# Routing stage: the low halves of ten weight chunks move from VectorE to GpSimd, with the scaling done once on ScalarE

## The diff under test

ScalarE now scales a chunk in place in the staging buffer (float32), waits for its own result, and rounds that into the high half. GpSimd subtracts the high half from the scaled chunk, writes the low half, and thereby frees the buffer. VectorE makes no low half in this stage. The same numbers are computed.

```diff
             @block.sync (unchanged)
                 for c in range(CHUNKS):
                     after(sp, wlo_ok, c - 1)
                     sp.dma_start(staged(w[:, c % 2, :], ...), expert_chunk(...)).then_inc(w_in[c % 2], 16)

+            @block.gpsimd
+            def _(pool):
+                for c in range(CHUNKS):
+                    pool.wait_ge(whi_ok, c + 1)
+                    nc.gpsimd.tensor_tensor(low_of(G, FIRST_CHUNKS + c), w[:, c % 2, :], high_of(G, FIRST_CHUNKS + c),
+                                            ALU.subtract).then_inc(wlo_ok, 1)
+
             @block.scalar
                 def weights(c):
                     act.wait_ge(w_in[c % 2], 16 * (c // 2 + 1))
-                    nc.scalar.activation(high_of(G, FIRST_CHUNKS + c), w[:, c % 2, :], ACT.Copy, scale=WSCALE).then_inc(whi_ok, 1)
+                    nc.scalar.activation(w[:, c % 2, :], w[:, c % 2, :], ACT.Copy, scale=WSCALE).then_inc(scaled_ok, 1)
+                    act.wait_ge(scaled_ok, c + 1)
+                    nc.scalar.activation(high_of(G, FIRST_CHUNKS + c), w[:, c % 2, :], ACT.Copy).then_inc(whi_ok, 1)
...
             @block.vector
-                def weights(c):
-                    dve.wait_ge(whi_ok, c + 1)
-                    nc.vector.scalar_tensor_tensor(low_of(G, FIRST_CHUNKS + c), w[:, c % 2, :], WSCALE,
-                                                   high_of(G, FIRST_CHUNKS + c), ALU.mult, ALU.subtract).then_inc(wlo_ok, 1)
...
                 v.memset(ones[:, :], 1.0)
-                weights(0)
-                weights(1)
                 dve.wait_ge(s_cnt, 1)
...
                     (end of pass q)
-                    if q + 2 < CHUNKS:
-                        weights(q + 2)
```

More of the change, by code:

```diff
@@ L973, in route @@
         w_in = [L.sem(f"w_in{i}_r") for i in range(2)]
-        whi_ok, wlo_ok = L.sem("whi_ok_r"), L.sem("wlo_ok_r")
+        scaled_ok, whi_ok, wlo_ok = (L.sem(f"{n}_r") for n in ("scaled_ok", "whi_ok", "wlo_ok"))
         CHUNKS = 4 * E - FIRST_CHUNKS
```

## The program it belongs to

```python
probs = softmax(xf @ router_w.T)                    # xf: 4096 x 256, 8 experts
topv, topi = top_k(probs, 2)
topv = topv / (topv.sum(-1, keepdims=True) + 1e-9)
cw = (one_hot(topi, e) * topv[..., None]).sum(axis=1)
h = gelu(einsum('td,edh->teh', xf, w1), approximate=False)
y = einsum('teh,ehd->ted', h, w2)                   # w1: 8 x 256 x 1024, w2: 8 x 1024 x 256
out = einsum('te,ted->td', cw, y)
```

## The kernel as it stood

| what | value |
|---|---|
| median of 3 runs | 1176.7 us (1174.6 to 1181.83) |
| profiled execution, its own time | 1178.49 us |
| its span, first to last instruction | 1176.7 us |
| TensorE / VectorE / ScalarE / GpSimd busy | 83% / 58% / 45% / 34% |
| routing, first VectorE operation to the table's end | 327.00 to 380.53 us of the span |

### Its profile

The page is one execution under the profiler, slowest core; times in us unless marked ns, Lnnn a source line. Parts: engine busy times, 40 slices in busy tenths (PEclk is TensorE's granted clock), DMA queues, the critical chain, the costliest instruction groups (busy, mean ns, idle before and its releaser), DMA issues. The chain is left out here.

```text
span 1176.7 us, 25405 instructions
## 1 busy us (share of the span) xinstructions
PE 977.4 (83%) x8252; PEld 659.6 (56%) x8253; DVE 688.2 (58%) x1618; ACT 525.2 (45%) x882; POOL 403.6 (34%) x535
## 2 busy tenths in 40 slices
PE   5588999997502899999999999999368888886996
PEld 3344555554302688888888888888223444343552
DVE  5845777775689344444444444444598888624652
ACT  3646777776314233333333333333035555543663
POOL 2165666762100333332221222211554443003441
PEclk9657999998755899999999999999669999997999
DMA  6132234323433111111111111111532221000112
GB/s 173 40 78 65 71 107 116 110 90 93 136 99 105 37 53 39 50 50 39 53 40 49 53 36 53 43 46 45 137 93 74 63 64 50 2 1 1 39 52 56
DMA packets 77349, 76.59 MB, mean 65 GB/s; under 512 B 25389, under 2 KB 70304, under 8 KB 77280
## 3 DMA queue, kind: packets, MB, share of 16 engines
q1 hardware_dynamic: 70464, 57.08, 16.8%
q0 software_dynamic: 6816, 18.62, 6.1%
HBM read 52.41 MB, written 23.25 MB: 64 GB/s over the span
## 5 line engine op out<-in xcount | busy, mean ns | idle before, releaser
L1295 DVE CAST hh_e<-h_e 128x512 f16<-128x512 f32 x156 | 66.3, 425 | 239.4 <-ACT h_e L1273 149.3
L1227 PE MATMUL up_ps<-xT_e,experts 128*128 128x256 f16 x624 | 171.4, 275 | 8.1 <-issue 6.6
L1228 PE MATMUL up_ps<-xT_e,experts 128*128 128x256 f16 x624 | 171.1, 274 | 0.0
L1229 PE MATMUL up_ps<-xT_e,experts 128*128 128x256 f16 x624 | 171.1, 274 | 0.0
L1241 PE MATMUL y_ps<-experts,hh_e 128*128 x624 | 170.1, 273 | 0.1
L1273 ACT ACTIVATE h_e<-up_ps 128x512 f32<-128x512 f32 x156 | 93.1, 597 | 172.6 <-PE up_ps L1229 172.6
L1242 PE MATMUL y_ps<-experts,hh_e 128*128 x624 | 170.1, 273 | 0.0
L1243 PE MATMUL y_ps<-experts,hh_e 128*128 x624 | 170.1, 273 | 0.0
L1168 POOL COPY idx_e<-token 128x2 int32 (+1 forms) x39 | 25.5, 653 | 320.9 <-PE xT_ps_e L1212 263.9
L1297 DVE TENSOR_TENSOR hh_e<-h_e,hh_e 128x512 f16<-128x512 f32 x156 | 108.1, 693 | 5.4
L1171 POOL DMA_INDIRECT x_e<-xh_scratch,idx_e x78 | 75.8, 972 | 41.9 <-POOL idx_e L1168 30.0
(11 more groups left out here) (268 smaller groups left out, 2028.5 us busy)
## 6 DMA issues: line engine op xcount, KB each, us to landing
experts<-in_L_ffn_w SPq DMA_DIRECT2D x22, 512.0 KB, 4.1
y_scratch<-y_e SPq DMA_DIRECT2D x39, 256.0 KB, 3.0
w_r<-in_L_ffn_w SPq DMA_DIRECT2D x10, 512.0 KB, 3.9
x<-in_x SPq DMA_DIRECT2D x32, 128.0 KB, 4.5
experts<-in_x SPq DMA_DIRECT2D x64, 64.0 KB, 2.5
x_scratch<-experts SPq DMA_DIRECT2D x16, 256.0 KB, 2.5
xh_scratch<-experts SPq DMA_DIRECT2D x16, 256.0 KB, 2.8
x_a<-x_scratch SPq DMA_DIRECT2D x32, 128.0 KB
```

Source lines behind the costliest of these rows:

```text
L1227: mm(out, w[0], xT[0][:, c, :], start=c == 0, stop=False)
L1228: mm(out, w[0], xT[1][:, c, :], start=False, stop=False)
L1229: last = mm(out, w[1], xT[0][:, c, :], start=False, stop=c == DC - 1)
L1295: nc.vector.tensor_copy(hh[0][:, q % 2, :], h[:, q % 2, :]).then_inc(hhi_ok, 1)
```

## A guess before measuring

VectorE was taken to bound the routing stage, with the two staging buffers then setting the pace. An earlier first pass, three buffer turns and a 5.2 us tail gave a gain of about 2 us: 1174.6 us, between 1171.2 and 1178.2.

## On the chip

The edit cost 0.61% of the run time.

The kernel became slower: 1185.63 us median of 16 runs (1178.1 to 1189.61) against 1177.15 us of 16 runs before (1172.12 to 1183.62). The ratio is 1.0061, with a 95% interval of 1.0036 to 1.0085; that is about 7 us (4 to 10). The prediction was 1174.6 us: a gain of about 2 us was forecast, and the kernel moved the other way.

A forecast was written before the change was run, and what follows sets the result against it.

The forecast's parts named there:

- 2.1 us less was forecast: Routing stage, ahead of the first pass: two low halves disappear, so that pass starts about 2.1 us earlier than 347.63.
- VectorE bounds the stage: Routing stage: VectorE works without a gap; ten low halves leave it, some 11.5 us if nothing else were in the way.
- the new pace: Routing passes: a late chunk holds up the pass; one buffer cycle of about 8.3 us serves two passes, against 7.7 us.
- GpSimd's subtraction takes 2.2 us: Low half of a chunk on GpSimd: 2.2 us taken, between readings of 1.8 and 2.9 us from other shapes.
- ScalarE's second operation: Staging loop: ScalarE does two operations per chunk instead of one, at 1.06 us each.
- the turn: One staging-buffer cycle: load 3.9 us, two ScalarE operations of 1.06 us, GpSimd's subtraction; about 8.3 us with signalling.
- the sum: Routing stage: chunk 3 near 348.3, chunk 9 at 373.2, then about 5.2 us; table ready near 378.4, not 380.5.
- the slower rival: Routing stage: GpSimd's subtraction takes 4 us beside VectorE, three turns grow by 5.4 us, kernel about 1180 us; no separate chance.

## Afterwards

### Why the prediction was wrong

**The main cause.** The change was forecast to gain about 2 us, and the kernel lost about 7 (1185.63 us against 1177.15). A subtraction on GpSimd and a VectorE operation with two inputs in SBUF do not run at the same time: whichever starts first runs to its end, and the other waits. VectorE therefore stands still for most of each 2.12 us subtraction, 1.8 us on average, and this replaces the 1.14 us that the low half took on VectorE itself. With ten such subtractions added to the kernel before, on tiles of their own and with nothing waiting for them, the routing stage (from the choice of experts to the token table) grew from 53.53 to 72.43 us. With the changed kernel's subtractions replaced by writes of about the same length (1.96 us a chunk) that read nothing, the stage fell from 60.47 to 49.42 us. What in the chip makes the two engines exclude each other, no run here shows.

The Trainium skill has this in "SBUF — State Buffer", section "Who interferes with whom": a VectorE instruction with two SBUF inputs contends with a GpSimd instruction that reads SBUF, not with one that only writes; the ports that the two engines share are an exclusive lock, and the order of issue decides which of them blocks. The traces agree in both directions: a VectorE row that came second went from 1.22 to 3.15 us, and a GpSimd row that came second from 2.12 to 3.15 us.

**The account.** A pass is one of the eight rounds in which VectorE builds the two one-hot factors of the token table, the row-hot (128x1024) and the half-hot (128x624). Before the first pass, two low halves leave VectorE (2.27 us from start to start) and three of its operations are held, by 1.39, 1.79 and 1.63 us: +2.54 us, where 2.1 us less was forecast. In the passes, eight low halves leave (8 x 1.14 = 9.1 us) and seven operations are held: three row-hots and three half-hots, each by about 1.92 us, and one small tensor_scalar that took 2.09 instead of 0.17 us, 13.5 us in all: +4.4 us. Together +6.94 us, which is the stage's growth and, within the interval, the kernel's (a ratio of 1.0061 is 7.2 us).

Point by point:

- VectorE bounds the stage and works without a gap; ten low halves, some 11.5 us in all, leave it: right but for one wait of 0.48 us for ScalarE, and only half of VectorE's side of the account.
- The two staging buffers and ScalarE's order set the new pace, 8.3 us for two passes: this mechanism exists and was hidden. With GpSimd only writing, VectorE waited 1.32 and 1.83 us for the table's matmuls, two passes took 7.36 us (8.01 us at the end), and the stage 49.42 us, near the 51.4 us of the forecast, which had the table ready at 378.4 us with a stage that starts at 327.0. In the kernel as changed, the pace was 9.26 us: two passes of 2.70 us of VectorE's work plus two holds of 1.93 us.
- GpSimd's subtraction takes 2.2 us: right, 2.12 us undisturbed, 2.56 us at the median; 2.2 was a choice between two readings of other shapes, 1.8 and 2.9 us, so its closeness is partly luck.
- ScalarE's second operation was counted into the turn. Added to the kernel before, with the low halves still on VectorE, it cost nothing (stage 53.54 us, kernel 1178.6 us, ratio 1.0011 with an interval of 0.9989 to 1.0034). With ScalarE's part of the change undone and GpSimd's kept, the stage still took 60.57 us.
- The step that failed: the sum let VectorE run freely beside GpSimd. Only the slower rival (a subtraction that takes 4 us beside VectorE's work on the same memory, and a kernel of about 1180 us) priced their common memory, and it lengthened GpSimd's operation, three turns of a buffer in all. In the changed kernel no subtraction took longer than 2.89 us; the charge falls on VectorE instead, which is the path, once per subtraction: ten holds, 18.3 us together. It made +6.94 us of the stage out of a forecast of about -2.

### What to carry to other kernels

A two-input operation moved from VectorE to GpSimd does not leave VectorE while VectorE's own work has two SBUF inputs: charge VectorE with most of the GpSimd duration (here 1.8 of 2.12 us a chunk on average, 18.3 us of holds over ten) against what it saves (here 1.14 us). In these traces the charge was not due where VectorE reduced one tile or had one of its two inputs in PSUM (rows below), and not on the one-hot operations where GpSimd only wrote. In a profile, look for a row of either engine that is longer than its twin and ends about when, or shortly after, a row of the other does: no wait and no idle column shows the hold. The trace of the kernel before has such rows already, in its first attention (below), so that the step that failed could have been suspected beforehand.

### What the runs showed of the hardware that was not expected

- The hold counts as busy time: VectorE's busy time in the routing stage rose from 51.19 to 58.13 us, by the 6.94 us by which the stage grew, with ten instructions fewer.
- Not every operation is held. In the changed kernel a one-input reduction ran at its usual 0.42 us during a subtraction (GpSimd from 331.36 us on), and the two-input operations behind it, usually 0.42 us, were held to 1.81 and 2.22 us. A scan with two inputs, 0.69 us before, took 2.32 us, and a small tensor_scalar 2.09 us:

```profile
331.36 4.38 POOL L992 TENSOR_TENSOR experts<-w_r,experts 128x1024 f16<-128x1024 f32 x2 [9.28 <-ACT experts L1001]
331.50 0.42 DVE L1059 TENSOR_REDUCE v_r<-pr_r 128x32 f32<-128x256 f32 x1
331.95 1.81 DVE L1060 TENSOR_TENSOR eq_r<-pr_r,v_r 128x256 f32<-128x256 f32 x1
333.80 2.22 DVE L1061 TENSOR_TENSOR eq_r<-eq_r,const 128x256 f32<-128x256 f32 x1
...
339.24 2.12 POOL L992 TENSOR_TENSOR experts<-w_r,experts 128x1024 f16<-128x1024 f32 x1 [3.50 <-ACT experts L1001]
339.58 2.32 DVE L1081 TENSOR_TENSOR_SCAN inc_r<-const,tot_r 128x256 f32<-128x256 f32 x1
...
381.01 2.56 POOL L992 TENSOR_TENSOR experts<-w_r,experts 128x1024 f16<-128x1024 f32 x1 [3.62 <-ACT experts L1001]
381.51 2.09 DVE L1121 TENSOR_SCALAR ends_r<-ends_r 128x8 f32<-128x8 f32 x1
```

- That tensor_scalar, on 128x8 float32 with one tensor input, takes 0.17 us undisturbed, and it was held behind a plain memset as well (0.90 us). The Trainium skill, in "SBUF — State Buffer", section "Who interferes with whom", lists tensor_scalar among the operations that can take both pairs of ports; these rows agree, but no run here varied it.
- The kernel before shows the hold too, and with a GpSimd operation that reads a single tile. In its first attention 11 of 32 GpSimd copies took 1.26 to 1.31 us where the others took 0.61; these 11 are the ones that started while VectorE made a low half, and each ended about 0.5 us behind it. A VectorE operation with one input in PSUM (`v_ps`) kept its usual 0.43 us beside a two-input operation of GpSimd:

```profile
148.30 1.23 DVE L881 SCALAR_TENSOR_TENSOR experts<-experts 128x1024 f16<-128x1024 f32 x1 [1.42 <-ACT experts L786]
...
148.69 1.30 POOL L591 COPY qcat<-experts 128x512 f16<-128x512 f16 x1 [2.05 <-ACT experts L769]
...
149.96 1.21 POOL L583 TENSOR_TENSOR experts<-keys,blocks 128x616 f16<-128x616 f16 x1
...
150.19 0.43 DVE L865 TENSOR_TENSOR o<-v_ps,rec 128x256 f32<-128x256 f32 x1
```
